# Transformer decoder on one core: the program's head in another order, the first 256 tokens' operations ahead of the rest

### What does this kernel compute?

```
...
# local attention, 16 heads of 8: each token attends to a window of 3, forward and backward
x = layer_norm(input_feature, g1, b1)
q, k, v = x @ Wq + bq, x @ Wk + bk, x @ Wv + bv
out_f = local_attn(windows(q, False), windows(k, False), windows(v, False))[:, :, 1, :]
out_r = local_attn(windows(q, True), windows(k, True), windows(v, True))[:, :, 1, :]
out = concatenate([out_f, out_r], axis=2) @ Wfb + bfb
out = layer_norm(out + x, g2, b2)
local = gelu(out @ Wo + bo)
...
# attention over the context
q = layernorm(x + local) @ Wq + bq
k, v = ctx_1024 @ Wk + bk, ctx_1024 @ Wv + bv
x = softmax(q @ k.T) @ v
...
```

### Which lines change?

The lists of TensorE, ScalarE, VectorE and GpSimd ahead of the first score block are put in another order. In the new one the first chunk's neighbour scores, sums, spread and join stand between the projections, and the first 256 tokens run through to their queries. The second 256 tokens stay in the head up to their join and statistics; the steps behind those stand between score blocks, as the last 512 tokens' steps did. Two context lots are turned ahead of the first score instead of five, and 12 behind it, two blocks apart, all in one bank of PSUM instead of two by turns. Several other PSUM banks change hands, the sum over the window is a function of its own, and the matrix products of the mixing layer share a bank and a copy. The context's load is issued without a wait for the early weights. GpSimd's additions of row vectors, its clearing of the head rows and their weights stand in pieces behind chosen blocks of the value loop, where they stood in one run before it. ScalarE's list (left out below) is reordered in the same way.

```diff
         def turned_bank(b):
-            return PS[:, 4 + b % 2, :].bitcast(F16).rearrange("p (k q) -> p k q", k=2)
+            return PS[:, 4, :].bitcast(F16).rearrange("p (k q) -> p k q", k=2)
...
-                if b >= 2:
-                    pe.wait_ge(s_ctx_kept, b - 1)
+                if b >= 1:
+                    pe.wait_ge(s_ctx_kept, b)
...
             sp.dma_start(SQUARES[:, 0:EARLY, :], a["squares"][:, 0:EARLY, :]).then_inc(s_sq, 16)
             sp.dma_start(X[:, HT:, :], rows[:, HT:, :]).then_inc(s_x2, 16)
-            sp.wait_ge(s_sq, 16)
-            sp.wait_ge(s_vec, 16)
             split = 4 * FIRST_LOTS
...
-        GROUP_BANKS = ((0, 1), (7, 6), (7, 6))
-        KEY_BIAS_BANK = (2, 7, 7)
-        NORMS = [(1, 0), (1, 1), (2, 0), (2, 1), (3, 0), (3, 1), (2, 2), (3, 2)]
+        GROUP_BANKS = ((6, 0), (7, 6), (5, 7))
+        KEY_BIAS_BANK = (2, 7, 5)
+        NORMS = [(1, 0), (1, 1), (2, 0), (3, 0), (2, 1), (3, 1), (2, 2), (3, 2)]
...
-        PIECE_BANK = (3, 4, 5, 1, 2, 6, 7, 3, 4)
+        PIECE_BANK = (3, 4, 5, 6, 7, 6, 7, 6, 7)
         CENTRES = [slice(c * CW, (c + 1) * CW) for c in range(CHUNKS)]
-        SUMS_BANK = (6, 7, 6)
+        SUMS_BANK = (6, 7, 3)
...
-        def local_divide(dve, c):
+        def local_add_up(dve, c):
             for k in range(2):
                 dve.wait_ge(s_lpv, 3 * c + 2 + k)
                 if k:
                     dve.wait_ge(s_lpa, 2 * c + 1)
                 dve.tensor_tensor(LA[:, CENTRES[c]], (LA if k else PV[:, 0, :])[:, CENTRES[c]], PV[:, k + 1, CENTRES[c]],
                                   ALU.add).then_inc(s_lpa, 1)
+
+        def local_divide(dve, c):
...
             project(pe, 0)
             project(pe, 1)
             opening_turn(pe, 1)
-            for n in range(2, len(PIECES)):
+            local_scores(pe, 0)
+            for n in range(2, 7):
                 project(pe, n)
-            local_scores(pe, 0)
             local_scores(pe, 1)
+            project(pe, 7)
+            local_sums(pe, 0)
+            local_spread(pe, 0)
+            project(pe, 8)
+            join(pe, 0)
             local_scores(pe, 2)
-            local_sums(pe, 0)
-            turn_lots(pe, range(0, 2))
-            local_spread(pe, 0)
             local_sums(pe, 1)
-            join(pe, 0)
+            matrices(pe)
+            turn_lots(pe, range(0, 1))
+            early_turn(pe, 2, 0)
+            local_sums(pe, 2)
+            local_out(pe, 0)
             local_spread(pe, 1)
-            local_sums(pe, 2)
-            matrices(pe)
-            early_turn(pe, 2, 0)
+            local_turn_back(pe, 0)
+            join(pe, 1)
             local_spread(pe, 2)
-            local_out(pe, 0)
-            join(pe, 1)
-            turn_lots(pe, range(2, 3))
-            local_turn_back(pe, 0)
-            early_turn(pe, 2, 1)
             mixing_matrix(pe)
-            local_out(pe, 1)
-            turn_lots(pe, range(3, 4))
+            turn_lots(pe, range(1, 2))
             early_turn(pe, 3, 0)
-            local_turn_back(pe, 1)
-            turn_lots(pe, range(4, 5))
             early_fold(pe, 0)
...
         def opening_dve(dve):
             early_statistics(dve, 1, 0)
+            early_apply_dve(dve, 1, 0)
             early_statistics(dve, 1, 1)
-            early_apply_dve(dve, 1, 0)
-            early_apply_dve(dve, 1, 1)
             dve.wait_ge(s_sq, 16)
             head_row_kinds(dve)
+            early_apply_dve(dve, 1, 1)
             dve.wait_ge(s_vec, 16)
             dve.tensor_tensor(BIASES[:, :], C["L0_xattn_bq"], C["L0_xattn_bk"], ALU.mult).then_inc(s_bb, 1)
             local_products(dve, 0)
+            local_shift(dve, 0)
             local_products(dve, 1)
             local_products(dve, 2)
-            local_shift(dve, 0)
+            local_invert(dve, 0)
+            local_add_up(dve, 0)
+            local_divide(dve, 0)
             local_shift(dve, 1)
-            local_invert(dve, 0)
+            early_statistics(dve, 2, 0)
             local_shift(dve, 2)
-            local_divide(dve, 0)
-            keep_lots(dve, range(0, 2))
+            early_apply_dve(dve, 2, 0)
             local_invert(dve, 1)
+            keep_lots(dve, range(0, 1))
+            local_add_up(dve, 1)
             local_divide(dve, 1)
-            early_statistics(dve, 2, 0)
             local_invert(dve, 2)
-            early_apply_dve(dve, 2, 0)
+            local_add(dve, 0)
+            early_statistics(dve, 3, 0)
+            local_add_up(dve, 2)
+            early_apply_dve(dve, 3, 0)
             local_divide(dve, 2)
             early_statistics(dve, 2, 1)
-            keep_lots(dve, range(2, 3))
-            local_add(dve, 0)
-            early_statistics(dve, 3, 0)
-            keep_lots(dve, range(3, 4))
-            early_apply_dve(dve, 3, 0)
-            local_add(dve, 1)
-            early_statistics(dve, 3, 1)
-            keep_lots(dve, range(4, 5))
+            keep_lots(dve, range(1, 2))
             early_low(dve, 0)
             dve.wait_ge(s_rows, 16)
 
...
             pool.wait_ge(s_const, 5)
             early_rstd(pool, 1, 0)
             early_rstd(pool, 1, 1)
-            rest_lots(pool, range(0, 3))
             local_values(pool, 0)
-            rest_lots(pool, range(3, 4))
+            rest_lots(pool, range(0, 2))
+            early_rstd(pool, 2, 0)
             local_values(pool, 1)
-            early_rstd(pool, 2, 0)
             local_values(pool, 2)
+            early_rstd(pool, 3, 0)
+            rest_lots(pool, range(2, 3))
             early_rstd(pool, 2, 1)
-            rest_lots(pool, range(4, 5))
-            early_rstd(pool, 3, 0)
-            rest_lots(pool, range(5, 6))
+            rest_lots(pool, range(3, 10))
             early_rstd(pool, 3, 1)
-            rest_lots(pool, range(6, CTX_LOTS))
-
-        TURN_LOT_AT = {2 * b - 8: b for b in range(5, CTX_LOTS - 1)}
-        TURN_LOT_AT[18] = CTX_LOTS - 1
+            rest_lots(pool, range(10, CTX_LOTS))
+
+        TURN_LOT_AT = {2 * b - 4: b for b in range(2, CTX_LOTS - 1)}
+        TURN_LOT_AT[22] = CTX_LOTS - 1
 
         def opening_queries_pe(pe, t):
-            if t == 0:
-                early_turn(pe, 3, 1)
-            if t == 3:
-                early_fold(pe, 1)
-            if t == 7:
-                join(pe, 2)
             if t in TURN_LOT_AT:
                 turn_lots(pe, [TURN_LOT_AT[t]])
+            if t == 3:
+                early_turn(pe, 2, 1)
+            if t == 5:
+                local_out(pe, 1)
+            if t == 7:
+                local_turn_back(pe, 1)
+            if t == 9:
+                join(pe, 2)
+            if t == 13:
+                early_turn(pe, 3, 1)
             if t == 15:
+                early_fold(pe, 1)
+            if t == 19:
                 early_turn(pe, 2, 2)
-            if t == 18:
+            if t == 21:
                 local_out(pe, 2)
-            if t == 21:
+            if t == 24:
                 local_turn_back(pe, 2)
+            if t == 33:
+                early_turn(pe, 3, 2)
+            if t == 36:
+                early_fold(pe, 2)
+            if t == 2 * BLOCKS - 1:
+                pe.wait_ge(s_cbs, EARLY_QUERIES)
...
         def opening_queries_dve(dve, t):
             if t - 1 in TURN_LOT_AT:
                 keep_lots(dve, [TURN_LOT_AT[t - 1]])
-            if t == 5:
+            if t == 8:
+                local_add(dve, 1)
+                early_statistics(dve, 3, 1)
+            if t == 12:
+                early_statistics(dve, 2, 2)
+            if t == 18:
                 early_low(dve, 1)
-            if t == 9:
-                early_statistics(dve, 2, 2)
-            if t == 22:
+            if t == 26:
                 local_add(dve, 2)
                 early_statistics(dve, 3, 2)
-            if t == 33:
+            if t == 38:
                 early_low(dve, 2)
+
+        def opening_between(pool, b):
+
+            if b in (4, 8):
+                own = slice(0, HT) if b == 4 else slice(HT, TT)
+                if b == 4:
+                    pool.wait_ge(s_rows, 16)
+                    pool.wait_ge(s_gt, len(NORMS))
+                done = pool.tensor_tensor(XN[:, own, :], XN[:, own, :], over_half(R["L0_xattn_bv"]), ALU.add)
+                if b == 8:
+                    done.then_inc(s_pb, 1)
+            if b in (12, 16):
+                own = slice(0, HT) if b == 12 else slice(HT, TT)
+                done = pool.tensor_tensor(X[:, own, :], X[:, own, :], over_half(R["L0_xattn_beta"]), ALU.add)
+                if b == 16:
+                    done.then_inc(s_pb, 1)
+            if b == 20:
+                pool.memset(HEAD_ROWS, 0.0).then_inc(s_cw0, 1)
+                pool.wait_ge(s_cw0, 1)
+            if b in (22, 28, 30, 32, 34, 36):
+                k, r = divmod((22, 28, 30, 32, 34, 36).index(b), 3)
+                head_row_weight(pool, k, r)
+            if b == 38:
+                pool.memset(MXP[:, :, :], 0.0).then_inc(s_cmz, 1)
```

(134 more changed lines are left out.)

### What did one profiled run look like?

One profiled execution on the slowest core, in us unless ns is written; L12 is line 12 of the kernel. 1 busy time (PEld: TensorE's weight loads), 2 busy tenths in 40 slices (PEclk: granted clock), 3 DMA queues, 4 the chain that ended last, 5 costly groups with the idle time before them and its releaser, 6 DMA issues. The chain is left out here.

```text
span 682.5 us, 14663 instructions
## 1 busy us (share of the span) xinstructions
PE 618.7 (91%) x5657; PEld 467.1 (68%) x5657; DVE 557.4 (82%) x1166; ACT 461.0 (68%) x775; POOL 309.2 (45%) x412
## 2 busy tenths in 40 slices
PE   3888979999999879799999898999999999899994
PEld 2687758999998755233333347788999888677773
DVE  4846799999998937988887448899999994789887
ACT  3645749887876646455766566797878987857661
POOL 1546456655566850233101228198888876000001
PEclk9969999999999989999999999999999999999998
DMA  7300000000005201100000011201110000000001
GB/s 222 123 0 1 1 1 2 1 3 1 2 2 185 64 0 38 29 0 1 1 1 1 2 32 63 62 1 34 32 32 3 1 1 2 1 2 1 2 1 32
DMA packets 11100, 16.82 MB, mean 25 GB/s; under 512 B 1548, under 2 KB 8856, under 8 KB 10776
## 3 DMA queue, kind: packets, MB, share of 16 engines
q1 hardware_dynamic: 10888, 15.89, 7.8%
q10 hardware_dynamic: 144, 0.01, 0.0%
HBM read 10.13 MB, written 0.52 MB: 16 GB/s over the span
## 5 line engine op out<-in xcount | busy, mean ns | idle before, releaser
L965 ACT ACTIVATE BIG<-BIG,PBIAS 128x512 f32<-128x512 f32 x208 | 143.4, 709 | 37.1 <-DVE BIG L1050 36.6
L1010 DVE TENSOR_TENSOR RM<-PS,RM 128x512 f32<-128x512 f32 x192 | 127.6, 675 | 19.3 <-ACT BIG L985 15.7
L985 ACT ACTIVATE BIG<-PS 128x512 f32<-128x512 f32 x208 | 119.1, 580 | 30.6 <-PE PS L900 26.2
L1050 DVE TENSOR_TENSOR BIG<-BIG,PS 128x512 f32<-128x512 f32 x200 | 131.6, 677 | 0.0
L898 PE MATMUL PS<-QH,CT 128*128 128x256 f16 (+1 forms) x408 | 111.2, 273 | 6.5 <-DVE RM L1010 5.5
L876 POOL TENSOR_TENSOR BIG<-BIG 128x512 f16<-128x512 f32 x96 | 111.6, 1164 | 11.3 <-ACT BIG L970 4.3
L928 PE MATMUL PS<-VN,BIG 128*128 128x129 f32 x832 | 111.7, 277 | 0.0
L900 PE MATMUL PS<-QH,CT 128*128 128x256 f16 (+1 forms) x408 | 111.2, 273 | 0.0
L899 PE MATMUL PS<-QL,CT 128*128 128x256 f16 (+1 forms) x408 | 111.2, 272 | 0.0
L1673 ACT ACTIVATE BIG<-PS 128x1024 f32<-128x1024 f32 (+3 forms) x96 | 73.7, 811 | 48.0 <-PE PS L1613 47.8
L928 PEld LDWEIGHTS PS<-VN,BIG 128*128 128x128 f32 x832 | 101.2, 191 | 1.0
(11 more groups left out here) (383 smaller groups left out, 1256.4 us busy)
## 6 DMA issues: line engine op xcount, KB each, us to landing
BIG<-BIG SPq DMA_DIRECT2D x2, 2048.0 KB, 8.8
VN<-in_ctx SPq DMA_DIRECT2D x1, 1664.0 KB
VN<-in_ctx SPq DMA_DIRECT2D x1, 1536.0 KB, 8.4
BIG<-in_L_ffn_W SPq DMA_DIRECT2D x6, 256.0 KB, 3.3
XN<-in_L_ffn_W SPq DMA_DIRECT2D x6, 256.0 KB, 3.1
BIG<-BIG SPq DMA_DIRECT2D x32, 32.0 KB, 1.9
XT<-in_L_ffn_W SPq DMA_DIRECT2D x4, 256.0 KB, 3.6
SQUARES<-in_squares SPq DMA_DIRECT2D x1, 960.0 KB, 6.5
```

What stands on the lines that cost most here:

```text
L965: act.activation(slot(b), slot(b), ACT.Exp, bias=PBIAS[0:rows_of(chunk(b)[1]), :]).then_inc(s_pr, 1)
L985: act.activation(slot(b), score_bank(b), ACT.Copy).then_inc(s_scc, 1)
L1010: dve.tensor_tensor(r, score_bank(b), r, ALU.max).then_inc(s_ring, 1)
L1050: dve.tensor_tensor(s2, s2, m.unsqueeze(1).broadcast_to([P, 2, QW]), ALU.subtract).then_inc(s_sub, 1)
```

### How long did it take before?

| | |
|---|---|
| time, median of 3 | 686.46 us (684.8 to 688.07) |
| profiled execution | 684.45 us, span 682.5 us |
| TensorE busy | 618.7 us (91%) |
| VectorE busy | 557.4 us (82%) |
| ScalarE busy | 461.0 us (68%) |
| GpSimd busy | 309.2 us (45%) |

### What was expected?

Ahead of the first score block only program order was taken to bound the kernel, a chain of short operations over four engines. 10 us earlier less 4 us given back made 6 us: 680.5 us, range 674 to 687.

### Did it help?

The edit saved 1.0% of the run time.

The changed kernel takes 678.76 us (677.56 to 680.49) against 685.8 us (the median of four runs; of the first three it is the 686.46 us above): the ratio is 0.9895, 95% interval 0.986 to 0.993, or 7.0 us less. Its profiled execution spans 676.2 us, 6.3 us less than before.

The account below looks back on a forecast made before the run.

Parts of the forecast that it names:

- About 6 us of idle time and 4 us of TensorE work off the head: Ahead of the first score block: both come off, so the first score comes near 46.5 us, 10 us earlier.
- 3.5 us come back by the moved steps and the shared bank: Score blocks behind the first score: three more lots, the second tokens' steps and one shared bank give back 3.5 us.
- GpSimd's pieces cost 0.5 us: First value blocks: GpSimd's rows may hold TensorE a fraction of a microsecond each time, 0.5 us allowed together.
- After the first attention nothing changes: Rest of the kernel behind the first attention: no change in time claimed.
- The other side: Head: low clock covers more, first score only 3 us earlier, 6 us given back, 689.5 us; slower had 0.10.

### Why was the prediction right?

**The main cause.** The first score block comes 10.3 us earlier (56.53 to 46.24 us), 4.4 us of that is paid again in the 38 score blocks up to the first value product, and GpSimd's rows (its additions of row vectors, clearing and weights) no longer lie in one run ahead of the value products, so that the lead is kept: the first attention ends 7.1 us earlier (241.1 to 234.0 us) and the kernel takes 7.0 us less (685.8 to 678.76 us). The prediction had 10 us earlier, 4 us given back and 680.5 us. An estimated 2 of the 7 us go with TensorE's granted clock, which it didn't count.

**No part carries it alone.** Undone one at a time, three of the four parts each take away more than half of the gain (ratio to the kernel before, run beside it; the changed kernel has 0.9895 and, in a second run, 0.9897). The early start's loss isn't clear of noise. The clock is TensorE's mean granted clock over all runs of the kernel; first score and end of the first attention come from one profiled execution each (those with the order, the pieces and the moves undone took 1.2, 1.3 and 2.8 us more than their medians):

| undone | ratio, 95% interval | clock | first score, us | first attention ends, us |
|---|---|---|---|---|
| nothing | 0.9897 (0.9869 to 0.9925) | 0.984 | 45.7 | 233.6 |
| order of the head | 0.9967 (0.9948 to 0.9985) | 0.974 | 51.1 | 240.6 |
| GpSimd's rows in pieces | 0.9977 (0.9958 to 0.9996) | 0.977 | 46.8 | 241.2 |
| moves behind the first score | 0.9956 (0.9936 to 0.9977) | 0.980 | 52.3 | 238.3 |
| early start | 0.9912 (0.9886 to 0.9938) | 0.980 | 47.4 | 236.9 |
| all (kernel before) | 1 | 0.978 | 56.5 | 241.1 |

The losses add up to more than the gain. Order, moves and start all lengthen the way to the first score, and the pieces decide whether a shorter one is of use; the clock is lower with each of them undone. Over the 86 runs on record, 0.01 of granted clock goes with 3.4 us between runs of one kernel. By that, as an estimate, the clock holds some 2 of the 7 us gained, and of what was lost about 3 of 5 us with the order undone, 2 of 5.5 us with the pieces and 1 of 4 us with the moves. So how much the order is worth apart from the clock stays open. The PSUM banks that changed hands behind the head weren't undone alone.

**Step by step.**

- "About 6 us of idle time and 4 us of TensorE work off the head." The sum was right, its parts were not, and that is luck in part. TensorE's idle time between the first transpose and the first score fell by 4.3 us (9.2 to 4.9), its busy time by 4.4 us (38.8 to 34.3), and 1.5 us came from a step that the prediction did not name: the first half of the tokens is normalized before the second half's statistics, so the first transpose comes at 6.99 instead of 8.52 us. With that start put back, the first score came 1.2 us later. Of the 4.4 us busy time most is clock, not moved work: the mean granted clock of the head rose from 0.86 to 0.91, and with each quarter of a microsecond weighted by its clock, the busy time fell from 32.6 to 31.4 us only. The term of 4 us of moved work was too large, and the clock made up for it.

- "3.5 us come back by the moved steps and the shared bank." Measured 4.4 us (51.1 instead of 46.7 us; the prediction read the 38 blocks as 43.5 us, which its sum doesn't use), with TensorE 3.7 us and VectorE 2.9 us busier in those blocks. The moved work is there: weighted by the clock TensorE's busy time rose by 2.2 us. The other 1.5 us is a stretch at half clock near 84 to 88 us, which the kernel before doesn't have. The bank's part isn't shown: TensorE waited 4.0 us for turned context lots to leave it, but its idle time in those blocks rose by 0.7 us only. With lots copied one block earlier TensorE's waits for them fell from 4.0 to 0.4 us, and the stretch kept its length (51.5 us, in a lower mean clock); the wait went over to VectorE. The kernel took 677.65 us, with an interval that overlaps the changed kernel's.

- "GpSimd's pieces cost 0.5 us." This step failed in kind, without harm to the sum. The pieces are not a cost beside the gain but the condition of it. From 92 to 112 us the changed kernel's TensorE didn't wait for GpSimd at all (0.9 us before). Before, the run of rows ended 3.74 us ahead of GpSimd's first cast for the value products. A lead over 3.7 us therefore meets the run, which cannot move up, since it waits for the last tokens' turn. With the rows in one run again the first cast waited until 101.34 instead of 95.29 us, TensorE stood for 3.6 us, the clock was 0.5 until about 109 us, and the kernel took 685.0 us against 686.9 us before. The row that shows it was GpSimd's idle time ahead of its first cast in the kernel before.

- "After the first attention nothing changes." It holds within 1 us: 7.1 us of lead there, 6.3 us in the span and 7.0 us in the median time.

- The other side, a low clock over more of the head, did not come: in the changed head it covers less. Undoing the order, the start or the moves brought a stretch at 0.5 from 48 to 50 us, where the changed kernel ran at 1.0, and a lower mean clock over the runs (0.974 to 0.980 instead of 0.984). A single stretch proves little: with lots copied one block earlier the clock was 0.5 from 46 to 48 us, though the lists are the changed kernel's up to the first score.

The Trainium skill (Perfetto Trace Analysis, Optimization Strategy) says that it may help to interleave regimes whose most-contended engine differs. Its condition isn't seen here, since TensorE is the busiest engine in the head as in the blocks (34.3 of 39.2 us, 44.1 of 51.1 us), but the advice held: with the second tokens' steps and three lots put back ahead of the first score, instead of between score blocks, the kernel took 683.41 us against 679.24 us.

### What carries over to other kernels?

Where many short operations on several engines lead up to a bulk loop, find the least that the loop's first step needs, order every engine's list for that, and place the rest between the loop's steps. Before counting an earlier start as gain, look for the first thing in the loop that doesn't come earlier with it: where that engine's earlier work can't move up, its idle time ahead of its first operation in the loop is the lead that it allows (here 3.74 us). And count the moved work again behind the first step: here 4.4 of 10.3 us came back.

### What did the runs show of the hardware?

The low clock can be the second half of what a wait costs: with GpSimd's rows in one run a wait of 3.6 us was followed by TensorE work that took some 3 us longer than in the changed kernel. TensorE's granted clock fell to 0.5, its level of 1.2 GHz, after gaps: in that kernel it did nothing from 100 to 102 us and its clock was 0.5 from about 102.4 to 109 us; with the moves put back it was busy 0.44 us from 44 to 46 us, and then ran at 0.5 from 48 to 54 us. Stretches of the latter kernel, the granted clock third from the end:

```profile
44.00:46.00 2.00, 0.44 (x2) 0.20 (x2) 1.93 (x8) 1.18 (x3) 0.52 (x3) 1.00 0.00 0
...
52.00:54.00 2.00, 2.00 (x12) 1.45 (x11) 0.69 (x1) 0.06 (x1) 0.35 (x1) 0.50 0.04 8
```

But not every gap did it. The kernel before, with little work for TensorE in two stretches in a row, kept 1.00, there and in the blocks behind:

```profile
46.00:48.00 2.00, 0.84 (x12) 0.60 (x9) 1.73 (x7) 0.00 (x0) 0.72 (x2) 1.00 0.00 0
48.00:50.00 2.00, 0.57 (x6) 0.58 (x6) 1.54 (x6) 0.90 (x3) 1.75 (x4) 1.00 0.00 0
```

The Trainium skill (TensorE: Matmul & The Clock Gate, What's actually happening) says that an idle engine falls back to half its clock and is released by activity; the trace agrees in part, 0.44 us of work in 2 us and then 0.5, but 0.84 and 0.57 us and then 1.00. The places recur but aren't fixed: two profiles of the changed kernel both have low clock near 26 to 30, 85 to 88 and 244 to 248 us, but the first of these stretches lasts 6.8 us in one and 3.4 us in the other. The kernel with lots copied one block earlier has one more, ahead of anything that its edit moves:

```profile
46.00:48.00 2.00, 1.69 (x11) 1.35 (x12) 0.12 (x2) 0.19 (x2) 2.00 (x3) 0.50 0.00 0
```
